# End of the attention ordered anew: own buffers for the last three normalised rows, the first expert tile's second layer in a free bank, the ranks behind it

**Profile.** How to read it: one execution, slowest core, us unless ns; L and a number is a source line. 1 busy time by engine, 2 the same in 40 slices (tenths; PEclk the granted TensorE clock), 3 DMA queues, 4 the chain that set the end, 5 groups by cost and what they waited for, 6 DMA issues and landing times.

```text
span 663.4 us, 20913 instructions
## 1 busy us (share of the span) xinstructions
PE 638.7 (96%) x6637; PEld 565.5 (85%) x6638; DVE 459.6 (69%) x1298; ACT 334.2 (50%) x741; POOL 312.5 (47%) x420
## 2 busy tenths in 40 slices
PE   7899999999999998889999999999999999999992
PEld 6699999999999988778888888888888888888871
DVE  5688888888888885579756556564655647777772
ACT  4678778877887764532423333242332424444441
POOL 7323577777667553873443333243332434333332
PEclk9999999999999988799999999999999999999997
DMA  6143445554454463334764333333333334443322
GB/s 205 46 158 122 129 157 170 170 164 146 148 187 133 142 164 131 106 69 74 139 92 67 50 48 56 57 51 51 50 55 54 44 56 59 51 54 55 53 33 24
DMA packets 89157, 63.37 MB, mean 96 GB/s; under 512 B 51489, under 2 KB 84775, under 8 KB 88935
## 3 DMA queue, kind: packets, MB, share of 16 engines
q1 hardware_dynamic: 75519, 43.95, 25.6%
q0 software_dynamic: 13440, 18.14, 16.7%
q10 hardware_dynamic: 104, 0.04, 0.0%
HBM read 28.08 MB, written 24.63 MB: 79 GB/s over the span
## 4 chain that ended last, share of the span: by engine, by line
PE 52%; DVE 2%; POOL 2%; issue 1%; DMA 1%; ACT 0%; POOLq 0%; DVEq 0%; ACTq 0%
PE banks L1700 20%; PE banks L1683 19%; PE banks L1718 7%; PE banks L1732 7%; DMA out_dram<-prob_t,meta 1%; POOL routed L813 1%; DVE prob L1270 0%; POOL l_exp L794 0%; DVE v_area L1272 0%; ACT stage L970 0%; POOLq L676 0%; DVE prob_t L1287 0%; DVE prob_t L1283 0%; PE banks L1653 0%; POOL rstd L767 0%
## 5 line engine op out<-in xcount | busy, mean ns | idle before, releaser
L961 ACT ACTIVATE stage<-banks,bias_t 128x256 f32<-128x256 f32 x200 | 83.8, 470 | 166.3 <-PE banks L1683 166.2
L1683 PE MATMUL banks<-x_t,w_hi 128*128 128x256 f16 x800 | 135.6, 276 | 0.0
L1700 PE MATMUL banks<-w,prob 128*128 x800 | 132.4, 273 | 0.6 <-DVE v_area L1272 0.6
L850 POOL DMA_INDIRECT out_dram<-prob_t,meta x46 | 75.4, 1640 | 98.5 <-DVE prob_t L1262 86.7
L1683 PE MATMUL banks<-x_t,w_lo 128*128 128x256 f16 x400 | 110.6, 276 | 0.0
L1700 PE MATMUL banks<-w,v_area 128*128 x400 | 109.1, 273 | 0.0
L1683 PEld LDWEIGHTS banks<-x_t,w_hi 128*128 x800 | 79.1, 99 | 10.0
L1700 PEld LDWEIGHTS banks<-w,prob 128*128 128x128 f16 x800 | 78.0, 98 | 10.0 <-issue 0.8
L970 ACT ACTIVATE stage<-banks,bias_t 128x128 f32<-128x128 f32 x168 | 52.6, 363 | 66.8 <-PE banks L1718 66.5
L813 POOL DMA_INDIRECT routed<-row,pos x64 | 71.0, 1109 | 27.9 <-issue 14.7
L1612 PEld LDWEIGHTS banks<-v_area,prob_t 128*128 128x128 f32 x640 | 74.0, 192 | 4.3 <-DVE attn L1093 0.7
(11 more groups left out here) (244 smaller groups left out, 1262.3 us busy)
## 6 DMA issues: line engine op xcount, KB each, us to landing
stage<-in_L_ffn_w_dram SPq DMA_DIRECT2D x32, 512.0 KB, 4.3
x_in<-in_x_dram SPq DMA_DIRECT2D x16, 256.0 KB, 3.7
x_res<-in_x_dram SPq DMA_DIRECT2D x16, 256.0 KB, 4.1
out_dram<-x_res SPq DMA_DIRECT2D x16, 256.0 KB, 2.7
routed<-pad_rows SPq DMA_DIRECT2D x9, 265.0 KB
out_dram<-prob_t,meta POOLq DMA_INDIRECT x67, 3.8
routed<-row,pos POOLq DMA_INDIRECT x64, 2.8
arena<-in_L_ffn_b_dram SPq DMA_DIRECT2D x1, 1024.0 KB, 5.4
```

Of the source, the lines that this page charges most:

```text
L850: pool.indirect_dma_start(out[:, :], bass.IndirectOffsetOnAxis(ap=meta_of(j, pj)[:, b, E:E + 1].bitcast(U32), axis=0), y[:, pj, b], None, ...
L961: ins = act.activation(hid[:, c], H[:, q, c % PER * SLOTS:(c % PER + 1) * SLOTS], ACT.Gelu_apprx_tanh, bias=k.bias_t[:, bass.ds(e * HC + c ...
L1683: mm = pe.matmul(H[:, q, c % PER * SLOTS:(c % PER + 1) * SLOTS], w[:, bass.ds(e, 1), i, c * P:(c + 1) * P].rearrange("p a n -> p (a n)"), ...
L1700: mm = pe.matmul(Y[pj][:, b * D:(b + 1) * D], h[:, pj, c, b * P:(b + 1) * P], w[:, bass.ds(e, 1), c, :].rearrange("p a n -> p (a n)"), sta ...
```

**Old kernel.**

| What | Before |
|---|---|
| Median of 3 runs | 665.48 us |
| Profiled execution, its own time | 665.24 us |
| Span of the profiled execution | 663.4 us |
| TensorE (PE) busy | 638.7 us, 96% |
| VectorE (DVE) busy | 459.6 us, 69% |
| ScalarE (ACT) busy | 334.2 us, 50% |
| GpSimd (POOL) busy | 312.5 us, 47% |
| Share of the chain that ended last | PE 52%, DVE 2%, POOL 2% |
| Mean granted clock of TensorE | 0.982 |

**Task.**

```python
# cross-attention (scores go through abs before the softmax)
scores = abs(q @ k.T / sqrt(16)); attn = softmax(scores); y = attn @ v
x = x + tanh(g_xattn) * (y @ Wo.T + bo)            # q from layernorm(x); k, v from ctx
# mixture of experts
xf = layernorm(x)
probs = softmax(xf @ w_router)                     # (tokens, 8)
topk_w, topk_idx = top_k(probs, 2)
h = gelu(xf @ w1[e] + b1[e])                       # 256 -> 1024
out = sum over the two experts of topk_w * (h @ w2[e] + b2[e])
x = x + tanh(g_ffn) * out
```

**Modification.**

- The normalised rows of the last three pairs (`PAIRS - 3` to `PAIRS - 1`) lie in `xn_t` and in the two halves of `x_in` in place of `x2_t`. The copy of the turned rows waits for the low halves of pairs before these only.
- The output of the second layer goes to the banks `NORM` and `PROJ` in place of `PROJ` and `TURN`.
- On TensorE, ScalarE and VectorE the order of the steps of the last pairs and of the first tiles is another. The ranks of the last pair stand behind the first half of the second layer of tile 0. The shares of the last pair stand behind the splits of tile 2. TensorE reads the expert numbers of tiles 0 and 1 within the last turn of the pipeline.
- `l_shift` and `mask` have two buffers, and the shares have a semaphore of their own.
- The padding rows are made in `turned` (the memory of `attn_t` and `x2_t`) behind the last pair's scatter, not in a buffer of their own in the setup; the write of the last padding region moves behind it.

```diff
-    Y = [PROJ, TURN]
+    Y = [NORM, PROJ]
...
-        attn_t = sb("attn_t", [P, KC, PAIR])
-        x2_t = sb("x2_t", [P, KC, PAIR])
+        turned = sb("turned", [P, 2, KC, PAIR])
+        attn_t, x2_t = turned[:, 0], turned[:, 1]
+        pad_rows = turned[:].rearrange("p a c n -> p (a c n)")[:, 0:SB * ROW].rearrange("p (b r) -> p b r", b=SB)
...
-        l_shift = sb("l_shift", [P, 2, E])
+        l_shift = sb("l_shift", [P, 2, 2, E])
...
-        mask = sb("mask", [P, 2, 2, E])
+        mask = sb("mask", [P, 2, 2, 2, E])
...
-        normed = x2_t[:].rearrange("p c n -> p (c n)").rearrange("p (t d) -> p t d", t=2)
+        x2_rows, last_rows = (x.rearrange("p c n -> p (c n)").rearrange("p (t d) -> p t d", t=2) for x in (x2_t, xn_t[:]))
...
-        ROUTER_OPS = 12
+        ROUTER_OPS = 9
+        SHARE_OPS = 3
+        shared, pad_made = sem("shared"), sem("pad_made")
...
+        def normed(j):
+
+            if j < LAST_PAIRS:
+                return x2_rows
+            return last_rows if j == LAST_PAIRS else x_in[:, j % 2]
...
+                        sp.wait_ge(pad_made, 2)
+                        sp.dma_start(routed[E * REGION:ROUTED, :].rearrange("(t p) r -> p t r", p=P),
+                                     pad_rows).then_inc(k.pads, 16)
                         for e in range(E):
                             at = sp.value_load(k.pad_at[0:1, e:e + 1], min_val=0, max_val=E * REGION - SLOTS)
                             sp.dma_start(routed[bass.ds(at, SLOTS), :].rearrange("(t p) r -> p t r", p=P),
-                                         k.pad_rows[:]).then_inc(k.pads, 16)
+                                         pad_rows).then_inc(k.pads, 16)
 
...
                 sp.dma_start(b2_b.rearrange("p e d -> p (e d)"),
                              t["L0_ffn_b2"].rearrange("e d -> (e d)").partition_broadcast(P)).then_inc(b2_ld, 16)
-                sp.dma_start(routed[E * REGION:ROUTED, :].rearrange("(t p) r -> p t r", p=P),
-                             k.pad_rows[:]).then_inc(k.pads, 16)
                 even(PAIRS + 1)
                 sp.wait_ge(wo_ps, PAIRS)
                 load_rows(sp, k, routed, 1, 1)
...
+                ready(pool, logit_ps, PAIRS - 1)
+                pool.memset(pad_rows, 0.0).then_inc(pad_made, 1)
+                pool.wait_ge(pad_made, 1)
+                pool.iota(pad_rows[:, :, ROW - 1:ROW].bitcast(I32), pattern=[[P, SB], [1, 1]], base=TOKENS,
+                          channel_multiplier=1).then_inc(pad_made, 1)
                 copy_meta(3, 1, 1)
                 copy_meta(4, 2, 0)
                 step(1, 0)
...
                     ready(act, factors2, j, FACTOR_OPS[1])
-                    ready(act, logit_ps, j - 1)
+                    if j < LAST_PAIRS:
+                        ready(act, logit_ps, j - 1)
+                    elif j == LAST_PAIRS:
+                        ready(act, q_ps, PAIRS - 1)
+                    else:
+                        ready(act, norm1, PAIRS - 1, 2)
                     for tile in range(2):
-                        act.activation(normed[:, tile], x_res[:, j % 2, tile], ACT.Identity,
+                        act.activation(normed(j)[:, tile], x_res[:, j % 2, tile], ACT.Identity,
                                        scale=rstd[:, 1, tile, 0:1], bias=offset[:, tile, 0:1]).then_inc(norm2, 1)
...
-                    act.activation(row_halves(j)[0], normed, ACT.Copy).then_inc(row_hi, 1)
+                    act.activation(row_halves(j)[0], normed(j), ACT.Copy).then_inc(row_hi, 1)
...
-                    ready(act, row_lo, j)
-                    act.activation(x2_t[:].rearrange("p c n -> p (c n)"), TURN, ACT.Copy).then_inc(x2t_sb, 1)
+                    ready(act, row_lo, min(j, LAST_PAIRS - 1))
+                    act.activation(x2_t.rearrange("p c n -> p (c n)"), TURN, ACT.Copy).then_inc(x2t_sb, 1)
...
@@ -1036,27 +1052,28 @@
                 copy_attention(PAIRS - 2)
                 normalise_row(PAIRS - 3)
                 copy_top(last)
-                high_row(PAIRS - 3)
                 route_exp(PAIRS - 4)
                 exponentials(last)
                 copy_rows(PAIRS - 3)
+                high_row(PAIRS - 3)
+                first, second = expert(act, 0), expert(act, 1)
+                normalise_row(PAIRS - 2)
                 copy_attention(PAIRS - 1)
                 route_exp(PAIRS - 3)
-                e = expert(act, 0)
                 act.wait_ge(w_lo, 2 * PAIRS)
-                gelu(0, e, 0)
-                normalise_row(PAIRS - 2)
+                gelu(0, first, 0)
+                gelu(0, first, 1)
+                gelu(0, first, 2)
+                copy_rows(PAIRS - 2)
+                gelu(0, first, 3)
                 high_row(PAIRS - 2)
-                gelu(0, e, 1)
-                copy_rows(PAIRS - 2)
-                gelu(0, e, 2)
                 normalise_row(PAIRS - 1)
+                gelu(1, second, 0)
+                copy_rows(PAIRS - 1)
+                gelu(1, second, 1)
                 high_row(PAIRS - 1)
-                gelu(0, e, 3)
-                copy_rows(PAIRS - 1)
-                e = expert(act, 1)
-                for q in range(HID_BANKS):
-                    gelu(1, e, q)
+                gelu(1, second, 2)
+                gelu(1, second, 3)
                 tile_pipeline(act, step, 2)
...
-                        ready(dve, row_sb, j - 1, 3)
-                        dve.tensor_tensor(mask[:], k.expert_no[:].unsqueeze(1).unsqueeze(1).to_broadcast([P, 2, 2, E]),
...
                     if part == 12:
+                        ready(dve, row_sb, j - 1, 3, 1)
                         dve.tensor_tensor(share[:], l_exp[:, :, 0:2], l_rec[:].unsqueeze(2).to_broadcast([P, 2, 2]),
-                                          ALU.mult).then_inc(router, 1)
+                                          ALU.mult).then_inc(shared, 1)
...
+                    ready(dve, scat[j % ROWS_HELD], j // ROWS_HELD - 1, 64)
...
@@ -1394,39 +1415,38 @@
                 even(PAIRS)
                 add_attention(PAIRS - 2)
                 row_statistics(PAIRS - 2)
-                low_row(PAIRS - 3)
                 inverse_sums(TILES - 1)
                 normalise_attn(TILES - 1)
                 route(PAIRS - 3, 1)
                 choose(PAIRS - 3)
                 add_attention(PAIRS - 1)
                 row_statistics(PAIRS - 1)
-                place_rows(PAIRS - 3)
-                shares(PAIRS - 3)
                 dve.wait_ge(pt_ps, 3 * TILES)
                 dve.wait_ge(av_ps, TILES)
                 split_hidden(0, 0, 0)
-                low_row(PAIRS - 2)
+                split_hidden(0, 0, 1)
+                place_rows(PAIRS - 3)
+                shares(PAIRS - 3)
+                low_row(PAIRS - 3)
                 route(PAIRS - 2, 1)
                 choose(PAIRS - 2)
+                split_hidden(0, 0, 2)
+                split_hidden(0, 0, 3)
                 place_rows(PAIRS - 2)
-                for q in range(1, HID_BANKS):
-                    split_hidden(0, 0, q)
-                shares(PAIRS - 2)
-                low_row(PAIRS - 1)
+                low_row(PAIRS - 2)
                 route(PAIRS - 1, 1)
                 choose(PAIRS - 1)
                 split_hidden(1, 1, 0)
                 place_rows(PAIRS - 1)
-                for q in range(1, HID_BANKS):
-                    split_hidden(1, 1, q)
+                split_hidden(1, 1, 1)
+                shares(PAIRS - 2)
+                low_row(PAIRS - 1)
+                split_hidden(1, 1, 2)
+                split_hidden(1, 1, 3)
+                finish_rows(0, 0, 0)
+                for q in range(HID_BANKS):
+                    split_hidden(2, 0, q)
                 shares(PAIRS - 1)
-
-                finish_rows(0, 0, 0)
-                split_hidden(2, 0, 0)
-                split_hidden(2, 0, 1)
-                split_hidden(2, 0, 2)
-                split_hidden(2, 0, 3)
...
+                    if j == PAIRS - 1:
+                        early_experts.extend(expert(pe, tile) for tile in range(2))
...
-                first, second = expert(pe, 0), expert(pe, 1)
+                first, second = early_experts
...
                 values(last - 1)
@@ -1833,30 +1855,30 @@
                 turn_rows(PAIRS - 3)
                 project_attention(PAIRS - 2)
                 values(last)
+                first_layer(0, 0, 0, first, 0)
                 router_logits(PAIRS - 3)
                 turn_attention(PAIRS - 1)
-                first_layer(0, 0, 0, first, 0)
+                first_layer(0, 0, 0, first, 1)
                 project_attention(PAIRS - 1)
+                first_layer(0, 0, 0, first, 2)
                 ranks(PAIRS - 3)
-                first_layer(0, 0, 0, first, 1)
                 turn_rows(PAIRS - 2)
-                first_layer(0, 0, 0, first, 2)
+                first_layer(0, 0, 0, first, 3)
                 router_logits(PAIRS - 2)
-                first_layer(0, 0, 0, first, 3)
```

(62 more changed lines are left out.)

**Forecast.** TensorE was taken to bound the kernel where the change acts. Some 10 us of gaps and low clock, less 1 to 2 us for a new wait and as much for clock, gave about 7 us: 658.5 us, range 655.5 to 662.5.

**Effect.** The kernel after the change takes 654.82 us (median of 4 runs, 653.12 to 656.03), against 665.6 us before (median of 4 runs, 664.07 to 665.98).

The account below looks back on a forecast made before the run.

Parts of the forecast that it names:

- the copy's wait for the low halves: End of attention: ScalarE's copy of turned rows waits for VectorE's low halves in a shared buffer, last time 4.46 us.
- the three gaps in front of the router logits: TensorE running dry at the end of attention for 1.08, 2.23 and 1.69 us; most of 5.0 us expected to go.
- the last link: End of attention: with the copy no longer waiting for the low halves, TensorE goes on earlier, through to the end.
- first-layer quarters in front of the logits: TensorE, end of attention: quarters of the first two tiles ahead of each logits step, helping remove most of 5.0 us.
- most of the gaps and half clock there go, for about 7 us: End of attention: 5.0 us of gaps, 3.35 and 1.7 us of low clock; some 10 us, about 7 after allowances.
- a new wait of 1 to 2 us: Second tile's first layer: its rows load only after the last output projection, which it now follows more closely; 1 to 2 us.
- the 1 to 2 us that the forecast allowed for clock: Allowance for TensorE's clock staying low, as much again as the new wait for the second tile's rows.
- The sum: Gaps and low clock at the end of attention, less allowances: about 7 us, from 665.5 to 658.5 us.
- The rival: Row load or moved ranks and shares open a 5 us gap, half clock for 6 to 7 us; about 668 us; slower: 0.05.

**Why the prediction was right in direction, short in size and wrong about the cause.**

**What made the kernel faster.** Some 6.3 of the 10.8 us came from two steps of VectorE that were moved, so that what TensorE needs no longer stands behind GpSimd. Before, a chain through GpSimd set the pace of the end of attention. From the second-last pair's output projection on TensorE to the end of that pair's power on GpSimd (e to the power of the shifted logits) it took 25 us, with eight scatters of 0.96 to 1.10 us each and a power of 2.93 us in it. It reached TensorE through VectorE, whose program had the second-last pair's shares (the weights of the two chosen experts, which need the power) in front of the last pair's choice of experts. The third expert tile (tile 2) began 36.3 us behind that projection before the change, and 30.0 us behind it after. The change puts the shares of the last two pairs behind steps that others wait for, with second masks and shifts and a semaphore of their own so that they can stand there, and gives the normalised rows of the last three pairs buffers of their own. With these parts, the new place of the padding rows and all else as of old, the kernel took 655.73 us (ratio to before 0.9872, 0.9818 to 0.9926), against 654.82 us (0.984) for the whole change; what the new orders add lies within the intervals. With the second-last pair's shares and the last ranks put back into the whole change it took 661.36 us (ratio 0.9925): some 6 of the 10.8 us were lost. Of the rest, 4.2 us went earlier, between the last scores and the values of the last tile; their cause is open (below).

**That the copy's wait for the low halves was the cause: right at the logits, wrong for the time.** The forecast read the three gaps in front of the router logits (5.0 us) as ScalarE's copy waiting for VectorE's low halves in a shared buffer, and expected own buffers to remove them. The waits are there, and with own buffers alone the logits' gaps went. But TensorE then waited 4.89 us at the next step, the last ranks, because VectorE stood for 4.50 us at the second-last pair's shares, waiting for GpSimd's power; the kernel took 663.63 us, 2.2 us less than before, and tile 2 still began 36.3 us behind the projection. In the kernel before, VectorE's own splits had ended only 0.08 us before these shares began, so the wait for GpSimd hardly showed there. The step that failed is the last link, that an earlier copy lets TensorE go on: the forecast took the engine named beside the wait for the one that set the moment, and did not follow the chain of waits one engine further.

**That first-layer quarters in front of the logits fill the gaps: wrong by themselves.** TensorE's new order alone gave 663.85 us. The first gap went and the third grew from 1.69 to 3.06 us.

**That most of the gaps and half clock there go, for about 7 us: right for that stretch.** From the values of the last tile to tile 2's first layer the two profiles differ by 6.28 us. The whole change reaches it, though not by the part that the forecast named, which alone gave 2.2 us; that the figure fits so closely is in part luck.

**That a new wait of 1 to 2 us comes for the second tile's rows: right.** The transpose of these rows was issued at 265.01 us, landed 5.7 us later, and TensorE waited 1.16 us. A wait of 1.17 us that was not forecast, for VectorE's placing of rows behind two splits, stands in front of the second logits. Half clock for about 3.6 us behind both (granted clock 0.55) costs 1.6 us (3.6 times 0.45), within the 1 to 2 us that the forecast allowed for clock.

**The sum: too small, because it began at 262 us.** From the last scores to the values of the last tile, 4.17 us went in the profiled pair, and no term of the sum stood for it: this is the second step that failed. The granted clock there was 0.83 from 240 to 250 us and 0.79 from 250 to 258 us, which is 3.4 us of full clock (10 times 0.17 and 8 times 0.21), and TensorE was idle for 0.67 us behind its read of the expert numbers. After, the clock was 1.00 and the gap gone. The trace of before showed that low clock to the forecast, which counted the stretches from 262 us on alone. With the read put back into the kernel after, the gap came back (0.78 us) and the time was 655.93 us, a difference that the runs do not resolve.

**What stays open.** The 4.17 us of that early stretch have no shown cause. Half clock between 235 and 258 us shows in the profiles of all four kernels with the old masks and padding rows (the kernel before, and the same with own buffers, with TensorE's new order or with the early read alone), and in none of the five with the new ones, though TensorE's gaps there look alike. One of the five, with the buffers and both shares moved and the old orders, shows it a little later (0.57 from 260 to 264 us). No run changed the masks or the padding rows alone. Whether the shares' move would do without own buffers was not tried either.

**The rival, that ranks and shares behind VectorE's splits open a gap of 5 us: wrong.** That move was the gain; shares left in front were what opened gaps. When, with own buffers, only the second-last pair's were moved, VectorE waited 8.16 us at the last pair's, TensorE 3.61 us behind that, and the kernel took 661.5 us.

**What to carry to other kernels.**

When an engine waits for a copy, follow the chain of waits back until it leaves the engines that only pass the wait on: here it led through ScalarE and VectorE to GpSimd. Put a step that needs a slow engine's result, and whose own result nobody needs soon, behind everything in its in-order program that others wait for; this takes a second buffer and a counter of its own. A part of such a change that is measured alone can look worthless (2.2 us for the buffers and 2.0 us for TensorE's order here), because the wait moves to the next step until the slow chain is off the path.

**What the runs showed of the hardware.**

An engine that works in program order hides a slow producer. With own buffers alone VectorE stood 4.50 us at the shares while the last logits lay ready. The Trainium skill, in PSUM — Partial Sum Buffer, section Engine vs sequencer instructions, says that the queues of ScalarE, VectorE and GpSimd are strictly first in, first out; this trace agrees: the last logits were there from 276.7 us, and VectorE took them at 282.54 us, behind the shares.

GpSimd's power of 16 elements for each partition took 2.93 and 3.10 us in the kernel before, where its product of 32 elements took 0.24 us in the median of 16 (0.69 us at most). Each scatter of 128 rows held it for 0.96 to 1.61 us, with about 0.3 us between two. The Trainium skill, in DMA: Bandwidth & Descriptors, section SWDGE vs HWDGE vs iDMA, says that descriptors of DMAs issued from GpSimd are computed by software on its cores; the rows agree in that the scatters keep GpSimd busy.

When TensorE's program reads two numbers from memory, TensorE can stand still, and the rows put the gap down to another engine. It is 0.67 to 0.86 us in all six profiles with the read behind the attention pipeline, each time named after VectorE's mask or choice, and there is no gap in the three profiles with the read within the pipeline's last turn.

The granted clock stood at its lower level (1.2 GHz of 2.4) behind the longer gaps: 0.50 behind the 2.23 us of the kernel before, behind 6.01 us with the early read alone, and behind 3.66 us with the shares put back. With the shares put back, tile 2 so came 5.6 us later than in the kernel after, more than the gap itself. A long gap is not the only thing that goes ahead of it: in the kernel before the clock was 0.67 from 244 to 248 us, where TensorE had stood still for no longer than 0.34 us since 235 us, and behind its gap of 1.69 us it stayed at 1.00.
